# Loading the expert rows of a mixture-of-experts layer from two queues into a deeper ring

## The edit

Quad rows are loaded by 32 partitions and two or four quads at a time, some by SyncE and some by ScalarE's queue; half of the quads is now issued ahead of the tail weights and the rest by ScalarE between its copies. The row buffers of the tile steps become a ring of eight steps, four of them in the quads' own buffers; the result buffers stay eight. The 16 diagonals are made on VectorE, two in each quad step, instead of on GpSimd. TensorE runs 38 matrix products whose result is not used around its first three turns.

```diff
@@ -29,13 +29,16 @@
 MISC_BANKS = 4
 QUAD = 32
 SLOT = 64
-GROUP = 8
+GROUP = 16
 STEPS = GROUP // 2
+Y_SLOTS = 8
 PT_SLOTS = 8
 
 SCALAR_STACKS = (1, 3, 6)
 SKIPPED = 32768
 COOLING = 140
+WARM = (14, 14, 10)
+QUAD_LOADS = ((0, 2), (2, 4), (4, 8), (8, 12), (12, 16))
 
 
 ORDER_OF_WORK = """
@@ -263,7 +266,8 @@
             return shared_region[:, loop_at[0] - words:loop_at[0]]
 
         quad_rows = loop_part(NQ * ROW).rearrange("p (s r) -> p s r", s=NQ)
-        tile_rows = loop_part(GROUP * ROW).rearrange("p (s r) -> p s r", s=GROUP)
+        late_rows = loop_part(GROUP // 2 * ROW).rearrange("p (s r) -> p s r", s=GROUP // 2)
+        tile_rows = [(late_rows if j < STEPS // 2 else quad_rows)[:, 2 * j % (GROUP // 2):2 * j % (GROUP // 2) + 2, :] for j in range(STEPS)]
         xt_in = loop_part(2 * 4 * P).rearrange("p (s m c t) -> p s m c t", s=2, m=2, c=DC)
         sil_in = loop_part(2 * F).rearrange("p (m f) -> p m f", m=2)
         h_in = loop_part(4 * F).rearrange("p (m x f) -> p m x f", m=2, x=2)
@@ -297,11 +301,11 @@
         erec_ok, hot_ok, picked_ok, exp_hot_ok = map(sem, ("erec_ok", "hot_ok", "picked_ok", "exp_hot_ok"))
         rows_filled, empty_ok, empty_sent = sem("rows_filled"), sem("empty_ok"), sem("empty_sent")
         row_sent = [sem(f"row_sent{i}") for i in range(2)]
-        quad_here = [sem(f"quad_here{i}") for i in range(NQ // 2)]
+        quad_here = [sem(f"quad_here{i}") for i in range(len(QUAD_LOADS))]
         row_here = [sem(f"row_here{i}") for i in range(STEPS)]
         up_staged, down_staged, slot_ok = sem("up_staged"), sem("down_staged"), sem("slot_ok")
         ln3_ok = sem("ln3_ok")
-        y_sent = [sem(f"y_sent{i}") for i in range(GROUP)]
+        y_sent = [sem(f"y_sent{i}") for i in range(Y_SLOTS)]
         (turned, xt_here, gu_done, sil_here, h_here, h_turned, ht_here, y_done, y_here, pair_here) = map(sem, (
             "turned", "xt_here", "gu_done", "sil_here", "h_here", "h_turned", "ht_here", "y_done", "y_here", "pair_here"))
         y_loaded = [sem(f"y_loaded{T}") for T in range(NT)]
@@ -336,6 +340,14 @@
 
             v = blocks.rearrange("p (a c) -> p a c", a=3)
             return (v[:, 1::-1, :], v[:, 2, :]) if h % 2 == 0 else (v[:, 1:3, :], v[:, 0, :])
+
+        quads = rows_dram.rearrange("(n x s) d -> x s n d", x=4, s=N)
+
+        def load_quads(eng, g, parts):
+
+            n0, n1 = QUAD_LOADS[g]
+            for x in parts:
+                eng.dma_start(quad_rows[x * QUAD:(x + 1) * QUAD, n0:n1, :], quads[x, 0:QUAD, n0:n1, :]).then_inc(quad_here[g], 16)
 
         block = stack.enter_context(nc.Block())
         NG = HEADS // 4
@@ -396,20 +408,13 @@
                     sp.dma_start(down_w[h * F:(h + 1) * F, e0:e0 + 16, :], wd[e0:e0 + 16, :, h * P:(h + 1) * P].rearrange("e f n -> f e n")) \
                         .then_inc(dw_in, 16)
 
-            quads = rows_dram.rearrange("(i x s) d -> i x s d", x=4, s=N)
-
-            def load_quad(n):
-
-                sp.dma_start(quad_rows[:, n, :], quads[n, :, 0:QUAD, :]).then_inc(quad_here[n // 2], 16)
-
             for i in range(2):
                 sp.wait_ge(row_sent[i], 16 * NT * TOP // 2)
-            for n in range(NQ // 2):
-                load_quad(n)
+            for g in range(2):
+                load_quads(sp, g, range(2))
+            load_quads(sp, 2, range(4))
             misc_wait(sp, ("sh_down", B - 1))
             load_experts(4)
-            for n in range(NQ // 2, NQ):
-                load_quad(n)
 
             sp.wait_ge(tiles_ok, 1)
             last = nc.sync.value_load(tile_i[0:1, 2 * M:2 * M + 1], min_val=0, max_val=MAX_LAST)
@@ -424,9 +429,13 @@
                     turned_by, taken_by = nc.sync.to_reg(s + QS - STEPS + 1), nc.sync.to_reg(s - STEPS + 1)
                     sp.wait_ge(turned, turned_by)
                     sp.wait_ge(pair_here, taken_by)
+                elif j >= STEPS // 2:
+
+                    for m in range(2):
+                        sp.wait_ge(y_sent[(2 * j + m) % Y_SLOTS], 16)
                 for m in range(2):
                     for x in range(2):
-                        sp.dma_start(tile_rows[x * SLOT:(x + 1) * SLOT, 2 * j + m, :], rows_dram[bass.ds(at[2 * m + x], SLOT), :]) \
+                        sp.dma_start(tile_rows[j][x * SLOT:(x + 1) * SLOT, m, :], rows_dram[bass.ds(at[2 * m + x], SLOT), :]) \
                             .then_inc(row_here[j], 16)
 
             for j in range(STEPS):
@@ -435,8 +444,8 @@
                 for j in range(STEPS):
                     load_rows(j, q * STEPS + j)
 
-            sent = nc.sync.to_reg(groups * 16 + 16 * (NQ // GROUP))
-            for j in range(GROUP):
+            sent = nc.sync.to_reg(groups * (16 * GROUP // Y_SLOTS) + 16 * (NQ // Y_SLOTS))
+            for j in range(Y_SLOTS):
                 sp.wait_ge(y_sent[j], sent)
             for T in range(NT):
                 sp.dma_start(y_back[:, T, :, :], y_dram[T * P * TOP:(T + 1) * P * TOP, :].rearrange("(p k) n -> p k n", k=TOP)) \
@@ -749,7 +758,7 @@
             halves = [slice(x * SLOT, (x + 1) * SLOT) for x in range(2)]
 
             def quad_turn(s):
-                pe.wait_ge(quad_here[s], 32)
+                pe.wait_ge(quad_here[next(g for g, (n0, n1) in enumerate(QUAD_LOADS) if n0 <= 2 * s < n1)], 64)
                 turn_rows(s, quad_rows[:, 2 * s:2 * s + 2, :])
 
             def quad_up(s):
@@ -763,8 +772,15 @@
             def quad_down(s):
                 down(s + 1, s if s else None, quarters, lambda m, x, half: down_w[half, 8 * s + 4 * m + x, :])
 
+            def warm(n):
+                for _ in range(n):
+                    pe.matmul(y_b[0][:, 0:P], spare, spare, start=True, stop=True, skip_group_check=True)
+
+            warm(WARM[0])
             for s in range(QS):
                 quad_turn(s)
+                if s < 2:
+                    warm(WARM[s + 1])
                 if s >= 2:
                     quad_turn_h(s - 2)
                 if s >= 1:
@@ -778,7 +794,7 @@
 
             def tile_turn(q, j):
                 pe.wait_ge(row_here[j], q * 64 + 64)
-                turn_rows(j, tile_rows[:, 2 * j:2 * j + 2, :])
+                turn_rows(j, tile_rows[j])
 
             def tile_up(j, s):
                 j %= STEPS
@@ -823,7 +839,7 @@
             tile_turn_h(-1, end - 1)
             tile_down(-1, end - 1)
 
-            pe.wait_ge(diag_ok, 1)
+            pe.wait_ge(diag_ok, NT * TOP // 2)
             for _ in range(COOLING):
                 pe.matmul(ht_b[0][:, 0:P], spare, spare, start=True, stop=True, skip_group_check=True)
             for T in range(1, NT, 2):
@@ -1027,11 +1043,12 @@
             def keep_y(j, here, sent):
 
                 eng.wait_ge(y_done, here)
+                at = 2 * j % Y_SLOTS
                 if sent is not None:
                     for m in range(2):
-                        eng.wait_ge(y_sent[2 * j + m], sent)
+                        eng.wait_ge(y_sent[at + m], sent)
                 for h in range(2):
-                    ins = A.copy(y_out[:, 2 * j:2 * j + 2, h * P:(h + 1) * P], y_b[h][:, 0:2 * P].rearrange("p (m n) -> p m n", m=2))
+                    ins = A.copy(y_out[:, at:at + 2, h * P:(h + 1) * P], y_b[h][:, 0:2 * P].rearrange("p (m n) -> p m n", m=2))
                 ins.then_inc(y_here, 1)
 
             def quad_silu(s):
@@ -1041,13 +1058,19 @@
                 keep_h(s, s + 1, s if s else None)
 
             def quad_keep_y(s):
-                keep_y(s % STEPS, s + 1, 16 * (s // STEPS) if s >= STEPS else None)
-
+                keep_y(s, s + 1, 16 * (2 * s // Y_SLOTS) if 2 * s >= Y_SLOTS else None)
+
+            for i in range(2):
+                eng.wait_ge(row_sent[i], 16 * NT * TOP // 2)
+            for g in range(2):
+                load_quads(eng, g, range(2, 4))
             for s in range(QS):
                 if s >= 2:
                     quad_keep_h(s - 2)
                 if s >= 1:
                     quad_silu(s - 1)
+                    if s < 5:
+                        load_quads(eng, 3 + (s - 1) // 2, range((s - 1) % 2 * 2, (s - 1) % 2 * 2 + 2))
                 if s >= 2:
                     quad_keep_y(s - 2)
 
@@ -1074,7 +1097,8 @@
                 keep_h(j % STEPS, s + QS + 1, s + QS)
 
             def tile_keep_y(q, j, s):
-                keep_y(j % STEPS, s + QS + 1, q * 16 + 16 * (QS // STEPS))
+                j %= STEPS
+                keep_y(j, s + QS + 1, q * (16 * GROUP // Y_SLOTS) + 16 * ((NQ + 2 * j) // Y_SLOTS))
 
             for j in range(STEPS):
                 if j < 2:
@@ -1412,8 +1436,13 @@
 
             for s in range(QS):
                 quad_turned(s)
-                if s >= 1:
+                if s == 0:
+                    misc_wait(eng, ("sh_up", B - 1, HC - 1))
+                else:
                     quad_hidden(s - 1)
+                for i in range(2 * s, 2 * s + 2):
+                    n = (2 * (i // TOP) + 1) * TOP + i % TOP
```

(18 more changed lines are left out.)

## The computation

```python
x = x + _L0_attn_ref(_layernorm(x), Wq, Wk, Wv, Wo)
x = x + _L0_xattn_ref(_layernorm(x), ctx_1024, xWq, xbq, xWk, xbk)
x = x + _L0_ffn_ref(_layernorm(x), router_w, router_bias, wg, wu, wd, swg, swu, swd)
# _L0_ffn_ref, E = 64 experts of F = 64, the K = 4 best of each token; flat is 1024 x 256
_, topk_idx = jax.lax.top_k(flat @ router_w + router_bias, K)
topk_scores = jnp.take_along_axis(softmax(flat @ router_w), topk_idx, axis=-1)
topk_scores = topk_scores / topk_scores.sum(axis=-1, keepdims=True)
comb = zeros(n, E).at[arange(n)[:, None], topk_idx].set(topk_scores)
g = silu(einsum('nd,edf->nef', flat, wg)); u = einsum('nd,edf->nef', flat, wu)
routed = einsum('ne,nef,efd->nd', comb, g * u, wd)
out = routed + shared          # shared: two dense experts of the same kind
```

## Baseline

| | us |
|---|---|
| median of 3 runs (lowest, highest) | 333.0 (331.34, 334.83) |
| the profiled execution | 332.09 |
| its span in the trace | 330.3 |
| busy in the span: TensorE, VectorE, ScalarE, GpSimd | 274.2, 198.5, 156.6, 149.7 |

### Profiler output for the unedited kernel

One profiled execution on the slowest core, in us unless ns is written; L12 is line 12 of the kernel. 1 busy time (PEld: TensorE's weight loads), 2 busy tenths in 40 slices (PEclk: granted clock), 3 DMA queues, 4 the chain that ended last, 5 costly groups with the idle time before them and its releaser, 6 DMA issues.

```text
span 330.3 us, 8594 instructions
## 1 busy us (share of the span) xinstructions
PE 274.2 (83%) x2976; PEld 215.3 (65%) x2976; DVE 198.5 (60%) x584; ACT 156.6 (47%) x396; POOL 149.7 (45%) x206
## 2 busy tenths in 40 slices
PE   0798998998999999988976979748399877786975
PEld 0576676587778877876765868636276665564964
DVE  1076796787798878766746585723036656574053
ACT  2133146676767589567742343003045756666001
POOL 3970112332431255548802547485246746566300
PEclk9999999999999999999997999967699999999799
DMA  8700963912650058201399412257455444441295
GB/s 250 239 2 1 172 104 64 170 29 69 175 162 5 9 157 250 90 20 58 69 256 219 113 66 80 64 135 218 148 162 155 140 118 129 127 121 66 83 359 213
DMA packets 48624, 41.83 MB, mean 127 GB/s; under 512 B 4595, under 2 KB 45508, under 8 KB 48588
## 3 DMA queue, kind: packets, MB, share of 16 engines
q1 hardware_dynamic: 43456, 32.30, 38.9%
q0 software_dynamic: 3840, 8.43, 7.3%
q10 hardware_dynamic: 1292, 0.62, 0.9%
HBM read 27.54 MB, written 15.79 MB: 131 GB/s over the span
## 4 chain that ended last, share of the span: by engine, by line
PE 36%; DVE 18%; SPq 17%; DMA 11%; issue 9%; POOL 5%; ACT 2%; ACTq 1%; DVEq 0%; POOLq 0%
SPq L429 8%; DMA rows_scratch<-sb_gate_up,sb_pos_i 3%; PE ps_m L494 3%; PE ps_m L454 3%; DMA sb_gate_up<-y_scratch 3%; POOL rows_scratch L1587 3%; DMA sb_attention_or_down<-rows_scratch 3%; SPq L373 3%; PE ps_m L503 3%; PE ps_m L661 3%; SPq L403 3%; DVE sb_m_raw L1194 2%; DVE sb_attention_or_down L1185 2%; PE ps_m L626 2%; PE ps_p L724 2%
## 5 line engine op out<-in xcount | busy, mean ns | idle before, releaser
L1587 POOL DMA_INDIRECT rows_scratch<-sb_gate_up,sb_pos_i x32 | 32.7, 1022 | 18.7 <-issue 7.5
L1602 POOL DMA_INDIRECT y_scratch<-sb_flat,sb_pair_i x32 | 31.7, 991 | 18.9 <-ACT sb_flat L1034 10.8
L1194 DVE TENSOR_REDUCE sb_m_raw<-ps_s 128x3 f32<-128x384 f32 x64 | 33.1, 553 | 10.9 <-PE ps_s L533 9.1
L715 PE MATMUL ps_s<-sb_ident,sb_attention_or_down 128*128 128x128 f32 x96 | 19.2, 328 | 23.0 <-DMA sb_attention_or_down<-rows_scratch 22.3
L1396 DVE COPY sb_attention_or_down<-ps_s 128x512 f32<-128x512 f32 x24 | 16.6, 692 | 30.4 <-PE ps_s L715 30.4
L715 PEld LDWEIGHTS ps_s<-sb_ident,sb_attention_or_down 128*128 128x128 f32 x96 | 13.8, 208 | 29.2 <-DMA sb_attention_or_down<-rows_scratch 22.8
L919 ACT ACTIVATE sb_attention_or_down<-ps_p 128x384 f32<-128x384 f32 x64 | 29.2, 486 | 7.6 <-PE ps_p L553 4.3
L1544 POOL TENSOR_TENSOR sb_rstd<-sb_mv,sb_neg_half 128x2 f32<-128x2 f32 x12 | 8.6, 716 | 49.1 <-DVE sb_mv L1134 49.1
L1578 POOL TENSOR_SCALAR_AFFINE_SELECT sb_attention_or_down<-sb_attention_or_down 128x512 f32<-128x512 f32 x32 | 20.4, 648 | 19.3 <-ACT sb_attention_or_down L919 19.1
L1602 POOL DMA_INDIRECT y_scratch<-sb_flat,sb_attention_or_down x16 | 15.8, 990 | 18.0 <-ACT sb_flat L1034 15.3
L1025 ACT COPY sb_attention_or_down<-ps_m 128x256 f32<-128x256 f32 x24 | 9.0, 373 | 23.9 <-PE ps_m L732 23.4
(11 more groups left out here) (220 smaller groups left out, 701.7 us busy)
## 6 DMA issues: line engine op xcount, KB each, us to landing
rows_scratch<-sb_gate_up SPq DMA_DIRECT2D x4, 1032.0 KB, 12.4
sb_attention_or_down<-rows_scratch SPq DMA_DIRECT2D x64, 64.5 KB
sb_gate_up<-in_L_ffn_wg SPq DMA_DIRECT2D x8, 512.0 KB, 5.3
sb_gate_up<-in_L_ffn_wu SPq DMA_DIRECT2D x8, 512.0 KB, 4.2
sb_attention_or_down<-in_L_ffn_wd SPq DMA_DIRECT2D x8, 512.0 KB, 10.3
sb_gate_up<-y_scratch SPq DMA_DIRECT2D x8, 512.0 KB, 7.4
sb_attention_or_down<-rows_scratch SPq DMA_DIRECT2D x16, 129.0 KB
sb_xres<-in_x SPq DMA_DIRECT2D x4, 256.0 KB, 4.7
```

Source lines behind the costliest of these rows:

```text
L715: ins = pe.transpose(xt_b[s % 2][:, (2 * m + c) * P:(2 * m + c + 1) * P], data[:, c, :], ident[:, :])
L1194: V.reduce_max(m_raw[:, h, :], score_banks[n % 2][:, 0:3 * P].rearrange("p (a b) -> p a b", a=3), AX.X) \
L1587: G.indirect_dma_start(rows_dram, bass.IndirectOffsetOnAxis(pos_i[:, n:n + 1], 0), fills[:, T % 2, kk, :], None) \
L1602: G.indirect_dma_start(y_dram, bass.IndirectOffsetOnAxis(places, 0), y_out[:, j, :], None, bounds_check=bound, oob_is_err=False).then_inc( ...
```

## Forecast, written ahead of the run

The prediction took SyncE's row-load queue as the bound: row loads 13 us earlier and no ring wait end sixteen 3.3 us steps 15 us earlier, less 2 us for sharing and ScalarE's issues, giving 320 us, range 314 to 328.

## Measured

The kernel now needs 4.1% less time.

The changed kernel takes 320.2 us (317.2 to 321.7, 4 runs) against 333.9 us (331.3 to 335.7, 4 runs) for the kernel before: ratio 0.9585, 95% interval 0.9484 to 0.9685. Its profiled execution took 319.3 us with a span of 317.5 us.

The account below looks back on a forecast made before the run.

Parts of the forecast that it names:

- SyncE's queue bounds the kernel where the change acts: Quad and tile-step row loads: SyncE issues every row load, 64 issues take 55.81 us, and TensorE waits for it.
- the sum: Whole forecast: row loads 13 us earlier, sixteen steps ending 15 us earlier, 2 us taken off, giving 320 us.
- The row loads start near 227.5, 13 us earlier: SyncE's queue before the tile steps: after quad loads and weights it reaches the row loads near 227.5 instead of 240.50.
- Eight quad loads: Quad loads left to SyncE, four of them half as large: about 6 us, by its rate of 7.23 us for eight full ones.
- The weights: Four tail weight loads on SyncE's queue, ahead of the row loads: 9.6 us as before.
- The ring of eight takes the wait before the fifth step away: Fifth tile step's loads: no wait for the ring to be emptied; four steps had taken 16.0 us, later ones 3.3 each.
- The sixteen steps go at the queue's 3.3 us and end near 280.5: Tile steps: sixteen at 3.3 us each, ending near 280.5 instead of 296.3.
- The forecast's 15 us: End of the sixteen tile steps: 15 us earlier, near 280.5 instead of 296.3.
- 2 us off for shared DMA engines: Loads of two queues and weights sharing DMA engines, and ScalarE issuing loads between its copies: 2 us taken off.
- GpSimd's scatters start earlier, without the diagonals: GpSimd: 48 scatters need about 61 us and must start earlier, which they can without the diagonals.
- The other side, ScalarE's issues stalling: ScalarE's quad loads stall behind weights and run-ahead rows, last quads as late as before: about 338 us; slower by over 1% 0.06.

## Afterwards

### Why the prediction was right, and where it was not

The main cause of the gain is that the rows come sooner, first those of the quads and then those of the tile steps, and it has two parts. Counted from the first quad load, TensorE's turn of the fifth quad step comes 6.9 us sooner (18.9 us after that load instead of 25.7), of which 6.7 us are left at the first tile step; 5.1 us of it came with the new form of the quad loads alone, in the kernel before. Behind that, SyncE comes to the rows of the tile steps 10.75 us after its first quad load instead of 29.35, and a ring of eight lets it use that lead: TensorE's turns waited 9.4 us for rows between 243 and 300 us, and in the changed kernel they wait 0. Neither half does it alone. With only the ring put back to four the kernel took 327.7 us, with only the quad loads put back 335.3 us, against 320.2 us with both and 333 us with neither; the new form of the loads alone, in the kernel before, gave 328.1 us. Not all of the lead is needed: with all quad loads on SyncE in the new form it comes to the row loads after 18.2 us, and the last tile turn is 2.7 us later.

The prediction was 320 us, from 314 to 328, and 320.2 us was measured. That the two lie so close is in part luck: the path that set the end was not the one that was summed. Step by step:

- *SyncE's queue bounds the kernel where the change acts.* Right for the kernel before: with all quad loads back on SyncE in their old form the changed kernel took 335.3 us, though ring, diagonals and added products stayed. The last issue ends at 296.3 and not at 295.84, where the transfer of the last rows begins; the sum uses 296.3.
- *The row loads start near 227.5, 13 us earlier.* Right in direction, too small: 224.02, and 18.6 us sooner counted from the first quad load. Two terms of the sum were mis-sized. Eight quad loads were put at 6 us and took 3.77. The weights were taken over at 9.6 us and took 5.4, because they had been slow behind the old quad loads: with only the form of these changed in the kernel before, the same four loads were issued in 4.0 us. The old quad loads kept only 0.21 of the DMA engines busy, at 66 GB/s; the prediction saw a queue that issues slowly and not what it issued. The Trainium skill's page "DMA: Bandwidth & Descriptors" (section "Why a DMA increments its semaphore by 16 and not by 1") says that a DMA uses the largest number of engines, up to 16, that divides the slowest dimension (of a size other than 1) of both its sides. The old source's slowest dimension is 4, the new one's 32, and by that rule the old form gets a quarter of the engines: the trace's 0.21 agrees. No run changes the leading dimension without the size of the loads, so the rule itself is argued here and not shown.
- *The ring of eight takes the wait before the fifth step away.* Right, but its price was not: in the kernel before SyncE waited only 1.8 us of the 16.0 us for a free buffer, and the 3 us that the sum takes off here were not saved, as the 64 issues took 55.9 us after the change and 55.8 before. The ring counts because of the lead: with a ring of four in the changed kernel SyncE waited 13.5 us for the first free buffer, the fifth tile step's rows came 6.9 us after it was freed, and TensorE idled 2.9 us there.
- *The sixteen steps go at the queue's 3.3 us and end near 280.5.* This is the step that failed. The last load was indeed issued by 279.9, but only because the earlier start and a slower queue cancelled (64 issues in 55.9 us instead of 53). What ended the steps was no longer the queue: TensorE's last turn came at 284.1, about 4 us after the last issue, at 2.6 us a step, without a wait for rows, counted from a first tile turn at 244.9, which in turn hung on the fifth quad step's rows at 232.1. The forecast's 15 us became 14.0 us at the last turn. Whether the 2.6 us are TensorE's own stays open: the two scatters of a step take GpSimd as long, and no run makes one of the two faster. The trace shows no engine waiting for a scatter between 245 and 286 us, but GpSimd's scatters go on without a gap over 0.31 us from 251.8 to 296.1 us.
- *2 us off for shared DMA engines.* Not shown as a cost. What the trace has is a stretch ahead of the tile steps: weights, quads and rows that run ahead meet between 224 and 232 us, the DMA share is 1.16 there (by the profile's count all engines are taken), and TensorE waits 5.55 us for the fifth quad step's rows. In the kernel before it waited 6.62 us at that step, and no run takes the sharing away.
- *GpSimd's scatters start earlier, without the diagonals.* They start at 225.3 instead of 228.8, but no part of the gain is seen from the diagonals: with them back on GpSimd the kernel took 317.4 us (316.2 to 321.1). GpSimd scatters without a pause longer than 1 us from the fifth quad step to the end.
- *The other side, ScalarE's issues stalling:* its pairs of issues took 0.8 to 0.9 us each, so they did not stall. The rows came late all the same, the fifth quad step's 7.8 us after the last of their issues ended, but 6.9 us sooner than before, counted from the first load.

The second queue's own part stays open. With all quad loads on SyncE in the new form the kernel took 324.0 us (318.6 to 327.2), and the profiled execution of it, the fastest of the four, ends only 1.8 us later than the changed kernel, counted from the first load. The Trainium skill's page "DMA: Bandwidth & Descriptors" (section "Issuing engines are not separate DMA queues") holds that a second issuing engine saves issue time only; the trace agrees so far, since SyncE comes to the row loads at +10.75 instead of +18.2 and the fifth quad step's turn moves by 1.8 us. No gain is seen from the added matrix products either: without them the kernel took 317.4 us (316.5 to 320.0).

### What to carry to other kernels

When a queue is late, look at what its slow entries are before counting them: the DMA share of a window in which only these loads run shows how much of the engines they use, and loads that kept 0.21 of them busy delayed what was queued behind them. A deeper ring and an earlier start need each other: the ring is worth what the queue can run ahead, and the lead is worth what the ring can hold. And when a wait is taken away, recompute the steps at the next engine's pace instead of at the old queue's, and look whether a second engine, here GpSimd, has the same pace.

### What the runs showed of the hardware that was not expected

- A load of 128 partitions whose source view begins with a dimension of 4 ran at 66 GB/s with 0.21 of the DMA engines busy; loads of 32 partitions for the same bytes, on the same queue, reached 126 GB/s and 0.50 in the same place. With the weights around them it was 176 to 192 GB/s before and 261 to 269 GB/s after.
- How long SyncE takes to issue a load changed with what was ahead of it: the four weight loads took 9.57 us behind the old quad loads, 5.42 us in the changed kernel, and 4.0 us where nothing but the form of the quad loads was changed.
- GpSimd's scatters, run one behind the other, were 1.31 us apart on average (33 of them from 251.8 to 295.1 us in the changed kernel), some 1.0 us of it busy and 0.3 us between two.
- TensorE's clock did not matter here where a wait followed: a mean granted clock of 0.84, a mean of the two levels, instead of 1.00 (2.4 GHz) up to the fourth quad step, after TensorE had waited for rows without added products, left the fifth quad step's turn where it was, 18.8 us after the first quad load.
